# Experts and combining in one block: biases by a picking matmul, expert outputs moved inside SBUF, token weights loaded behind the last expert weights

## What was changed

`experts` and `combine` become one block, written out without loops over registers. The four bias rows of a group are no longer loaded; all 64 biases of each layer are loaded once, and a matmul with a matrix of zeros and ones (`pick`, made by GpSimd from the identity) gives each row of the group its expert's bias. The pooled tokens are read without the copy. The first group's first-layer weights are loaded during `route`. Expert outputs go by eight DMAs a group, instead of four, from `oe` into `oe_all` in SBUF. The second layer and the combining have one and four PSUM banks instead of two and eight. The token weights have five buffers, and their first five loads stand on SyncE's queue behind the last expert weights.

```diff
--- before.py
+++ after.py
...
+GE = 4
...
-def route(nc, d, x_sb, pooled):
+def route(nc, d, x_sb, pooled, weights):
...
                     sp.dma_start(dst[:], d[name]).then_inc(loaded, 16)
+                w1, w1_loaded = weights
+                load_w1(sp, d, w1, w1_loaded, 0)
...
-def experts(nc, d, pooled):
-
-    G = 4
-    NGRP = E // G
+def expert_weights(nc, st):
+    w1 = [st.sb("w1_0", [C, GE, H])]
+    w1_loaded = [st.sem(f"w1_loaded{i}") for i in range(2)]
+    return w1, w1_loaded
+def load_w1(eng, d, w1, w1_loaded, g):
+    eng.dma_start(w1[g % 2][:], d["w1"][g * GE:(g + 1) * GE, 0:C, :].rearrange("e c h -> c e h")
+                  ).then_inc(w1_loaded[g % 2], 16)
+def load_w2(eng, d, w2, w2_loaded, g):
+    eng.dma_start(w2[g % 2][:], d["w2"][g * GE:(g + 1) * GE, 0:H, :].rearrange("e (q j) o -> q e (j o)", j=KE)
+                  ).then_inc(w2_loaded[g % 2], 16)
+def experts_and_combine(nc, d, x_sb, pooled, weights, out):
+    NGRP = E // GE
+    NP = B // 2
+    NWN = 5
+    w1, w1_loaded = weights
     with ExitStack() as ctx:
         st = Store(nc, ctx)
+        w1 = w1 + [st.sb("w1_1", [C, GE, H])]
+        w2 = [st.sb(f"w2_{i}", [128, GE, KE, C]) for i in range(2)]
+        w2_loaded = [st.sem(f"w2_loaded{i}") for i in range(2)]
         ident = st.sb("ident_e", [128, 128])
-        ones = st.sb("ones_e", [1, B])
-        w1 = [st.sb(f"w1_{i}", [C, G, H]) for i in range(2)]
-        b1 = [st.sb(f"b1_{i}", [1, G, H]) for i in range(2)]
-        w2 = [st.sb(f"w2_{i}", [128, G, KE, C]) for i in range(2)]
-        b2 = [st.sb(f"b2_{i}", [1, G, C]) for i in range(2)]
-        xe = [st.sb(f"xe{i}", [C, G, B]) for i in range(2)]
+        pick = [st.sb(f"pick{i}", [E, GE, B]) for i in range(2)]
+        b1 = st.sb("b1", [E, H])
+        b2 = st.sb("b2", [E, C])
         he = st.sb("he", [128, H])
         he_t = st.sb("he_t", [128, KE, 128])
         oe = [st.sb(f"oe{i}", [128, C]) for i in range(2)]
+        oe_all = st.sb("oe_all", [2 * E, NP, C])
+        wn = [st.sb(f"wn_c{i}", [2 * E, L]) for i in range(NWN)]
         ps_h = [st.ps(f"ps_eh{i}", [128, H]) for i in range(2)]
         ps_t = st.ps("ps_et", [128, KE, 128])
-        ps_o = [st.ps(f"ps_eo{i}", [128, 512]) for i in range(2)]
+        ps_o = st.ps("ps_eo", [128, 512])
+        ps_c = [st.ps(f"ps_c{i}", [128, 512]) for i in range(4)]
...
+        oe_moved = st.sem("oe_moved")
+        wn_loaded = [st.sem(f"wn_loaded{i}") for i in range(NWN)]
         mm_done = st.sem("mm_done")
         added = st.sem("added")
         stored = st.sem("stored")
+        MOVES = 2 * GE * 16
         with nc.Block() as block:
+            def load_wn(eng, j):
+                eng.dma_start(wn[j % NWN][:], d["s_wn"][j]).then_inc(wn_loaded[j % NWN], 16)
+            @block.sync
+            def _(sp):
+                load_w2(sp, d, w2, w2_loaded, 0)
+                load_w1(sp, d, w1, w1_loaded, 1)
+                load_w2(sp, d, w2, w2_loaded, 1)
+                for g in range(2, NGRP):
+                    sp.wait_ge(h_done, g - 1)
+                    load_w1(sp, d, w1, w1_loaded, g)
+                    sp.wait_ge(o_done, g - 1)
+                    load_w2(sp, d, w2, w2_loaded, g)
+                for j in range(NWN):
+                    load_wn(sp, j)
+                for b in range(B):
+                    sp.wait_ge(added, b * 2 + 2)
+                    sp.dma_start(out[b], x_sb[:, b, :]).then_inc(stored, 16)
+                sp.wait_ge(stored, 16 * B)
+            def pe_first(pe, g):
+                pe.wait_ge(w1_loaded[g % 2], 16 * (g // 2) + 16)
+                pe.wait_ge(pick_ready, g + 1)
+                if g >= 2:
+                    pe.wait_ge(he_ready, g - 1)
+                bank = ps_h[g % 2]
+                nc.tensor.matmul(bank[:], pick[g % 2][:].rearrange("e a b -> e (a b)"), b1[:], start=True, stop=False,
+                                 skip_group_check=True)
+                for c in range(GE):
+                    last = nc.tensor.matmul(bank[32 * c:32 * c + 32, :], pooled[:, g * GE + c, :], w1[g % 2][:, c, :],
+                                            start=False, stop=True, skip_group_check=True)
+                last.then_inc(h_done, 1)
+            def pe_turn(pe, g):
+                pe.wait_ge(he_ready, g + 1)
+                if g:
+                    pe.wait_ge(het_ready, g)
+                for j in range(KE):
+                    last = nc.tensor.transpose(ps_t[:, j, :], he[:].rearrange("q (a j) -> q j a", j=KE)[:, j, :],
+                                               ident[:])
+                last.then_inc(t_done, 1)
+            def pe_second(pe, g):
+                pe.wait_ge(w2_loaded[g % 2], 16 * (g // 2) + 16)
+                if g:
+                    pe.wait_ge(oe_ready, g)
+                nc.tensor.matmul(ps_o[:, 0:C], pick[g % 2][:].rearrange("e a b -> e (a b)"), b2[:], start=True, stop=False,
+                                 skip_group_check=True)
+                pe.wait_ge(het_ready, g + 1)
+                for j in range(KE):
+                    for c in range(GE):
+                        last = nc.tensor.matmul(ps_o[32 * c:32 * c + 32, 0:C], he_t[:, j, 32 * c:32 * c + 32],
+                                                w2[g % 2][:, c, j, :], start=False, stop=(j == KE - 1),
+                                                skip_group_check=True)
+                last.then_inc(o_done, 1)
+            @block.tensor
+            def _(pe):
+                pe.wait_ge(loaded, 48)
+                pe_first(pe, 0)
+                for g in range(NGRP):
+                    pe_turn(pe, g)
+                    if g + 1 < NGRP:
+                        pe_first(pe, g + 1)
+                    pe_second(pe, g)
+                pe.wait_ge(oe_moved, MOVES * NGRP)
+                for j in range(NP):
+                    pe.wait_ge(wn_loaded[j % NWN], 16 * (j // NWN) + 16)
+                    for q in range(2):
+                        for h in range(2):
+                            n = 4 * j + 2 * q + h
+                            if j:
+                                pe.wait_ge(added, n - 3)
+                            nc.tensor.matmul(ps_c[n % 4][:], oe_all[E * q:E * q + E, j, :],
+                                             wn[j % NWN][E * q:E * q + E, h * 512:(h + 1) * 512]).then_inc(mm_done, 1)
+            @block.gpsimd
+            def _(pool):
+                pool.wait_ge(loaded, 48)
+                for g in range(NGRP):
+                    if g >= 2:
+                        pool.wait_ge(o_done, g - 1)
+                    apart(pool, waits_apart)
+                    nc.gpsimd.tensor_copy(pick[g % 2][:], ident[0:E, g * GE:(g + 1) * GE].unsqueeze(2)
+                                          .to_broadcast([E, GE, B])).then_inc(pick_ready, 1)
+            def act_gelu(act, g):
+                act.wait_ge(h_done, g + 1)
+                if g:
+                    act.wait_ge(t_done, g)
+                nc.scalar.activation(he[:], ps_h[g % 2][:], ACT.Gelu).then_inc(he_ready, 1)
+            def act_move(act, g):
+                act.wait_ge(oe_ready, g + 1)
+                if g:
+                    act.wait_ge(oe_moved, MOVES * g)
+                for c in range(GE):
+                    for q in range(2):
+                        e = g * GE + c
+                        act.dma_start(oe_all[E * q + e:E * q + e + 1, :, :],
+                                      oe[g % 2][32 * c + q:32 * c + 32:2, :]).then_inc(oe_moved, 16)
             @block.scalar
             def _(act):
...
+                act.dma_start(ident[:], d["c_ident"]).then_inc(loaded, 16)
+                act.dma_start(b1[:], d["w1"][:, C, :]).then_inc(loaded, 16)
+                act.dma_start(b2[:], d["w2"][:, H, :]).then_inc(loaded, 16)
+                act_gelu(act, 0)
+                for g in range(NGRP):
+                    if g + 1 < NGRP:
+                        act_gelu(act, g + 1)
+                    act_move(act, g)
+                for j in range(NWN, NP):
+                    act.wait_ge(mm_done, 4 * (j - NWN) + 4)
+                    load_wn(act, j)
+            def dve_turned(dve, g):
+                dve.wait_ge(t_done, g + 1)
+                if g:
+                    dve.wait_ge(o_done, g)
+                nc.vector.tensor_copy(he_t[:], ps_t[:]).then_inc(het_ready, 1)
+            def dve_oe(dve, g):
+                dve.wait_ge(o_done, g + 1)
+                if g >= 2:
+                    dve.wait_ge(oe_moved, MOVES * (g - 1))
+                nc.vector.tensor_copy(oe[g % 2][:], ps_o[:, 0:C]).then_inc(oe_ready, 1)
             @block.vector
             def _(dve):
...
+                for g in range(NGRP):
+                    dve_turned(dve, g)
+                    dve_oe(dve, g)
+                for n in range(4 * NP):
+                    dve.wait_ge(mm_done, n + 1)
+                    xs = x_sb[:, n // 2, (n % 2) * 512:(n % 2) * 512 + 512]
```

(65 more changed lines are left out.)

## The program it belongs to

```
topv, topi = top_k(softmax(x @ gate_w.T + gate_b, tokens), 8)     # per image b, expert e
pooled[b,e,:] = sum_k x[b, topi[b,k,e], :] * topv[b,k,e]
h   = gelu([pooled, 1] @ weight1[e])     # 64 x (128+1) x 512
out = [h, 1] @ weight2[e]                # 64 x (512+1) x 128
outputs[b, topi[b,k,e], :] += out[b,e,:] * topv[b,k,e]
result = t + outputs                     # 32 x 128 x 1024
```

## Where the time went without the edit

| what | value |
|---|---|
| median of 3 runs (lowest, highest) | 3007.92 us (3005.14, 3011.26) |
| the profiled execution's own time, its span | 3010.03 us, 3007.3 us |
| mean granted TensorE clock, share of full speed | 0.965 |
| from 2780 us to the end: DMA traffic | 62.29 MB, mean 262 GB/s |
| load of one layer's weights for a group, 32 of them | 1024 KB |
| store of an image, 32 of them, issue to landing | 512 KB, 6.3 us |
| load of a pair's token weights, 16, issue to landing | 512 KB, 4.8 us |
| store of one expert's outputs to `s_oe`, 64, issue to landing | 16 KB, 4.9 us |
| load of a pair's expert outputs, 16, issue to landing | 64 KB, 6.1 us |
| VectorE's addition to an image, 64 | 685 ns each |

### Profiler output for the unedited kernel

How to read it: one execution, slowest core, us unless ns; L and a number is a source line. 1 busy time by engine, 2 the same in 40 slices (tenths; PEclk the granted TensorE clock), 3 DMA queues, 4 the chain that set the end, 5 groups by cost and what they waited for, 6 DMA issues and landing times. The chain is left out here.

```text
span 3007.3 us, 152845 instructions
## 1 busy us (share of the span) xinstructions
PE 2788.6 (93%) x64703; PEld 2524.1 (84%) x64703; DVE 1736.9 (58%) x9555; ACT 2053.2 (68%) x6698; POOL 719.7 (24%) x1225
## 2 busy tenths in 40 slices
PE   0699999999999999999999999995999999899775
PEld 0699999999999999999999999994888888899331
DVE  6555555555555555555555555545777778566115
ACT  4477777777777777777777777763888888566100
POOL 0122222222222222222222222222111111232000
PEclk9999999999999999999999999997999999999558
DMA  6000000000000000000000000001111110001768
GB/s 251 3 4 5 5 5 5 5 5 5 5 5 5 5 5 5 5 5 5 5 5 5 5 5 5 5 4 44 36 36 36 36 36 16 31 36 43 254 234 333
DMA packets 64107, 116.04 MB, mean 39 GB/s; under 512 B 24480, under 2 KB 30176, under 8 KB 63296
## 3 DMA queue, kind: packets, MB, share of 16 engines
q1 hardware_dynamic: 50800, 86.80, 8.1%
q10 hardware_dynamic: 10320, 11.09, 1.2%
q0 software_dynamic: 2304, 8.39, 0.7%
HBM read 79.51 MB, written 26.35 MB: 35 GB/s over the span
## 5 line engine op out<-in xcount | busy, mean ns | idle before, releaser
L574 DVE CUSTOM_DVE_ANT_1 h_parts<-ps_ta,h_parts 128x64 f16<-128x64 f32 x1024 | 230.0, 225 | 659.7 <-ACT ps_ta L494 658.6
L492 ACT ACTIVATE h_parts<-ps_ha,z_undo 128x64 f16<-128x64 f32 x1024 | 318.3, 311 | 319.6 <-PE ps_ha L414 282.9
L414 PE MATMUL ps_ha<-h_parts,w_hi 128*128 128x32 f16 x8192 | 519.5, 177 | 0.1
L414 PE MATMUL ps_ha<-h_parts,w_lo 128*128 128x32 f16 x8192 | 514.8, 176 | 0.0
L414 PE MATMUL ps_hb<-h_parts,w_lo 128*128 128x32 f16 x8192 | 514.8, 176 | 0.0
L414 PE MATMUL ps_hb<-h_parts,w_hi 128*128 128x32 f16 x8192 | 514.5, 176 | 0.0
L414 PEld LDWEIGHTS ps_ha<-h_parts,w_hi 128*128 128x128 f16 x8192 | 395.1, 96 | 62.4 <-issue 52.3
L414 PE MATMUL ps_ha<-h_parts,w_hi_s 128*128 128x32 f16 x8192 | 368.9, 176 | 0.5 <-DVE none L574 0.5
L414 PE MATMUL ps_hb<-h_parts,w_hi_s 128*128 128x32 f16 x8192 | 359.6, 176 | 0.0
L414 PEld LDWEIGHTS ps_hb<-h_parts,w_hi 128*128 128x128 f16 x8192 | 349.8, 96 | 0.0
L414 PEld LDWEIGHTS ps_ha<-h_parts,w_lo 128*128 128x128 f16 x8192 | 349.7, 96 | 0.0
(11 more groups left out here) (275 smaller groups left out, 7869.2 us busy)
## 6 DMA issues: line engine op xcount, KB each, us to landing
w<-in_w SPq DMA_DIRECT2D x32, 1024.0 KB
x_sb<-in_x SPq DMA_DIRECT2D x8, 2048.0 KB, 22.9
r_b<-s_ln SPq DMA_DIRECT2D x32, 512.0 KB, 3.5
out_y<-x_sb SPq DMA_DIRECT2D x32, 512.0 KB, 6.3
s_wn<-wn POOLq DMA_DIRECT2D x16, 512.0 KB, 3.0
wn_c<-s_wn ACTq DMA_DIRECT2D x16, 512.0 KB, 4.8
sm<-rows SPq DMA_DIRECT2D x384, 1.0 KB, 2.0
w_stage<-in_L_conv_w_hh SPq DMA_DIRECT2D x1, 1024.0 KB, 5.2
```

The lines of the kernel that those rows point to most:

```text
L414: ins = nc.tensor.matmul(ps_h[half][i][:, p, m % 2, s // 2, :], w[:, k, m * 128:(m + 1) * 128], hx[q][:, k, r, :], start=False, stop=last, ...
L492: nc.scalar.activation(h_hi[p][:, 2 * half:2 * half + 2, s, :], z, ACT.Tanh, scale=z_undo[:, 0:1]).then_inc(hi_ready[half], 1)
L574: nc.vector.tensor_tensor_reduce(h_lo[p][:, 2 * half:2 * half + 2, s, :], h[half][:], h_hi[p][:, 2 * half:2 * half + 2, s, :], H_SCALE, -3 ...
```

## A guess before measuring

The prediction took TensorE and the chain of moves to bound the experts, and the queues' 415 GB/s combining. About 3 us won before combining and 22 in it, together 25 to 28, gave 2981 us, between 2962 and 2996.

## Measured

The kernel now needs 0.78% more time.

| | before | after |
|---|---|---|
| median (lowest, highest) | 3006.53 us (3004.38, 3011.26), 4 runs | 3030.05 us (3027.11, 3032.37), 4 runs |
| span of the profiled execution | 3007.3 us | 3030.4 us |
| first matmul of the experts | 2801.1 us | 2798.1 us |
| mean distance of the 16 copies of outputs | 7.09 us | 9.82 us |
| first matmul of combining | 2927.2 us | 2968.4 us |

The ratio is 1.0078, with a 95% interval of 1.0065 to 1.0091: slower. The two traces share it out. Combining starts 41.2 us later (2968.4 - 2927.2) and is 18.1 us shorter (80.1 - 62.0), which makes the 23.1 us between the spans. The 41.2 us are 15 distances between copies, each 2.73 us longer (9.82 - 7.09), and 2.9 us more from the last copy to combining, less the 2.7 us by which the first copy comes earlier.

The account below looks back on a forecast made before the run.

Parts of the forecast that it names:

- I put the groups at 7.6 us: Experts: eight issues (about 4 us) plus landing (4.9) chain to 7 to 9 us a group; 16 groups 122 us, against 118.
- The way to the other side: Experts: moves queue behind 2 MB of weights, 10 us a group, 40 us lost, about 3022 us; slower had chance 0.04.
- the 25 to be won: Whole kernel: about 3 us won up to combining and 22 in combining, together 25 to 28 us.
- The waits for small bias loads: Experts: 13.6 us of TensorE's bias waits after the start go, or turn into waits for the weights themselves.
- The start: Before the first group: about 4 us less of TensorE's 6.8 us wait; first weights are there, three small loads are not.
- Combining: Combining: 22.5 MB at 415 GB/s take 54 us, some 58 with start and last store, against 80: 22 won.
- a start and a last store: Combining: the addition that takes the 54 us of queue time to some 58 us.
- The bias matmuls on TensorE: Experts: they keep their number of columns, so a group's work on TensorE stays.

## Looking back

### Why the prediction was wrong

The prediction was 2981 us, in a range of 2962 to 2996, and faster; the measured time is 3030.05 us, slower than before by 0.78%. The prediction named the mechanism that decided the outcome, but gave its main term the wrong size, and with it the whole the wrong sign.

**The main cause.** Moving the expert outputs inside SBUF by eight DMAs a group made a chain on ScalarE's queue, since a set was issued only when the set before had landed. Up to the start of the eighth issue a set took about 4.5 us, and from there to its landing 5.4 to 6.5 us, beside 2 MB of weights. That is 10.4 us a group in the steady stretch, and the Gelu, which stands behind the issues, passes it on to TensorE as 41.6 us of waits. The first matmul of combining comes 41.2 us later than before, and the 18.1 us won in combining don't pay for that. Taking away only the wait for the landing gave 2999.1 us (30.9 less), two issues in place of eight 3002.0 us (28.1 less), both edits at once 3000.5 us (29.6 less), and the outputs stored to DRAM again, with the rest of the change kept, 2998.1 us (32.0 less). So neither eight issues nor the wait costs these 30 us by itself; the chain of both does. With half of the weights' bytes the landings fell to 2.1 to 5.3 us and the kernel to 3006.2 us. The Trainium skill, "DMA: Bandwidth & Descriptors", section "Queues, rings and completion order", says that the queues of SyncE and ScalarE run on the same 16 engines, and that on each of these DMA engines the write to a DMA's semaphore lands only after every earlier write of that engine, across its queues. The traces fit this: moves issued beside 2 MB of weights landed after 5.4 to 6.5 us, those with nearly empty queues after 1.87 us. That it is this ordering rather than plain sharing of the rate, no run shows.

**The failed step: "I put the groups at 7.6 us".** The prediction computed issue 4 us plus landing 4.9 us, gave 7 to 9 us a group, and then took a value near the bottom, by TensorE's 7.4 (one distance; the mean of the kernel before was 7.09). The chain took 10.4 us, and the mean distance was 9.82. The eight issues take 5 us and not 4, and from the start of the last of them to the landing it is about 5.9 us. The 4.9 us was a median over all stores of the kernel before. Over all 128 moves the median is even 2.3 us; what holds the chain is the last one of a set, issued 1 to 2 us after the weights. The first matmul of combining came 44 us later than forecast (2968.4 instead of 2924), 33 of them by the distance between groups (15 times 2.2). The way to the other side that the prediction named, 10 us a group and 3022 us, is what happened, and its chance of 0.04 was far too small: the upper end of the stated 7 to 9 us alone would have cost 22 us (16 times 1.4) of the 25 to be won.

**The waits for small bias loads, which would go "or turn into waits for the weights themselves".** They turned. With the outputs stored to DRAM again TensorE waits 26.8 us for weights; in the changed kernel, whose groups take 10 us anyway, only 2.4. In part they come from the order of SyncE's queue: the first layer's weights of the next group stand behind a wait for the second layer of an older one. Issuing them first took the kernel with two moves and no wait from 3000.5 to 2975.8 us, and the waits from 30.9 to 22.9 us. So a time like the forecast could be had, but by an edit that the change doesn't make. Whether the order alone, with the eight moves kept, would help was not tried.

**The start.** The prediction took 4 us off the wait before the first group, since its weights would be there. This missed too: the wait grew by 1.8 us. TensorE's first matmul of the experts, before and after (last figure: idle before it, and what ended that):

```profile
2801.14 1.93 PE L1585 MATMUL ps_eh<-w,xe 128*32 128x512 f32 x8 [6.79 <-DMA b<-in_w]
2798.10 2.04 PE L1606 MATMUL ps_eh<-b,pick 64*128 64x512 f32 x2 [8.60 <-POOL pick L1663]
```

The loads of all biases take 6.3 us to land, and `pick` is made only then. In the changed kernel and its six variants the wait is 8.6 to 9.2 us. That the first matmul still comes 3.0 us earlier is the luck of one execution: there `route` made its last copy of pooled tokens 4.9 us earlier (2789.5 against 2794.4), and in six variants of the changed kernel, with the same `route`, that copy starts anywhere from 2788.6 to 2794.3 us. Counted from that copy, combining starts 46.1 us later and not 41.2.

**Combining.** 58 us were forecast and 62.0 came, 61.9 to 62.4 in the six variants. The bound was right, 22.5 MB, at 392 to 420 GB/s from 2975 to 3025 us. Too small was the term of 4 us for a start and a last store: the first further load and the first store are issued only 3.9 and 4.5 us after the first matmul, at 2972.3 and 2972.9 us, the queues move 68 GB/s until 2975 us, and in the last 5 us the rate falls to 297.

**The bias matmuls on TensorE** were put at no cost, and cost little. A group's two sets take 2.07 and 0.79 us at half clock where the old ones took 1.93 and 0.65, together 0.28 us a group or 4.5 us in 16. With the outputs stored to DRAM again the groups still come every 6.97 us, below the 7.09 of before.

### What to carry to other kernels

A chain of issue and landing is priced by its last member, behind whatever large transfer the same event releases, and not by the median landing; when the sum comes near to the engine's own time a group, forecast the sum. Count the issues: eight small DMAs held ScalarE's queue for 5 us, and the Gelu behind them. Here that cost time only together with the wait for their landing, so look first for a wait that makes issue and landing one chain; a second semaphore, one for each buffer, was enough to break it. When a wait on a small load goes, look at what is in flight beside it, since the larger load may be the real bound, and its place in the issuing queue matters.

### What the runs showed of the hardware

A move of 8 KB inside SBUF took 0.61 us of ScalarE's queue at the median, a store of 16 KB to DRAM 0.45, and two moves of 32 KB 1.14 together: the issue costs by the DMA and hardly by its bytes here. The landing of 1.87 us with nearly empty queues is near the fixed cost of about 2.0 us which the Trainium skill, "DMA: Bandwidth & Descriptors", section "Anatomy of one DMA — SWDGE (gpsimd) path", gives for DMAs that GpSimd issues; these were issued by ScalarE.

The same weights moved at different rates for the time that the queues were busy. In the stretch from 2800 to 2915 us the kernel before moved 293 GB/s at a DMA share of 0.85, and the one with outputs through DRAM 289 at 0.83. With moves inside SBUF it was less for the share: 215 at 0.65 in the changed kernel, 250 at 0.80 with two moves and no wait, 304 at 0.91 with the other order of the weight loads. The last two issue the same moves, so their size alone does not set it. Why was not tried.

The granted clock over that stretch was 0.68 with two moves and no wait and 0.83 with the other order of the weight loads, at 83.7 and 83.4 us of busy time. It was 0.63 in the changed kernel, busy for 82.6 us, and 0.62 in the kernel before, busy for 99.4 us. How evenly the groups come does not order these: in the changed kernel they come most evenly, from the second on every 9.0 to 11.2 us, at one of the lowest clocks. What raised the clock stays open.
